# One fused product for turned tokens and gate logits, and a re-ordered start and end of the expert blocks

### What does this kernel compute?

```python
x = layernorm(x + attention(x, W_qkv, W_f, b_f, W_out, b_out))
# attention: q, k -> relu(t @ W_f + b_f); out = q (k^T v) / (q . sum k + 1e-6); out @ W_out + b_out
logits = einsum('bsd,ed->bse', x, gate_w)
topk_probs, topk_idx = top_k(softmax(logits), 2)
h = gelu(x @ w1[expert] + b1[expert]); y = h @ w2[expert] + b2[expert]
x = layernorm(x + sum_k topk_probs[k] * y[k])
```

### Which lines change?

The logits and the transposes of a batch's four tiles become one float32 product per tile, whose moving operand is the identity beside the centred gate weights (136 columns); three tiles' results lie in one bank and the fourth in another. The first norm waits for the scaled logits, and the ranks for the first norm. Block 0's rows are turned ahead of the last two outputs, and its low part is made ahead of the last batch's zT. In the last batch the copy of the second Gram half stands behind both halves of the norm's split; in the other batches it stands between them. The norm chain and the scaled logits of the last batch move behind block 2's low rows. The last two blocks, not only the last, take their second layer and result by halves. The scratch of the late table uses other space.

```diff
@@ TensorE
                 for j in range(TILES):
-                    last = mm(psS_l[:, j, :], zT[:, j * P:(j + 1) * P], gwc[:, :], start=True, stop=True)
-                last.then_inc(l_pe, 1)
-                for j in range(TILES):
-                    last = pe.transpose(psO_z[:, j, :], zT[:, j * P:(j + 1) * P], con("ident"))
+                    last = mm(z_at[j], zT[:, j * P:(j + 1) * P], turn_gate[:, :], start=True, stop=True)
                 last.then_inc(z_pe, 1)
...
                 pe.wait_ge(route, ROUTE_STEPS * o + HOT_AT)
+                pe.wait_ge(x1_done, TILES * (o + 1))
                 mm(psS_c[:, :, :], tri_b[:, :], hot_sum[:, :, :], start=True, stop=False)
...
+                    if b == B and c == CH - 1:
+                        turn_rows(0)
                     if prev and c:
                         output(c - 1)
...
                 if n == 0:
-                    pe.wait_ge(qn_done, CH * B)
+                    pe.wait_ge(qn_done, CH * B - 1)
...
-                    if n == NBLK - 1 and t == 0:
+                    if n >= HALVED and t == 0:
                         last.then_inc(e_half, 1)
...
             for n in range(NBLK + 2):
-                if n < NBLK:
+                if 1 <= n < NBLK:
                     turn_rows(n)
@@ ScalarE
             def first_norm(p):
-                act.wait_ge(ln_step, LN_STEPS * (p + 1))
+                act.wait_ge(route, ROUTE_STEPS * p + 2)
...
-                    for h in range(2):
+                    def gram_copy(h):
                         act.wait_ge(g_pe, 2 * b + h + 1)
                         if h == 0:
                             act.wait_ge(m_pe, 2 * b)
                         hi(gm[:, h * 512:(h + 1) * 512], psG[:, h, :]).then_inc(g_done, 1)
-                        if h == 0 and prev:
-                            fill(p)
-                    act.wait_ge(r_l, b)
-                    for h in range(2):
+
+                    def norm_half(h):
                         half = slice(h * S // 2, (h + 1) * S // 2)
                         act.wait_ge(n_step, N_STEPS * b + 2 + h)
                         hi(r_hi[:, half], rn[:, 1, half]).then_inc(r_h, 1)
                         hi(r_rest[:, half], rn[:, 1, half], scale=con("take")[:, 1:2]).then_inc(r_h, 1)
+
+                    gram_copy(0)
+                    if prev:
+                        fill(p)
+                    act.wait_ge(r_l, b)
+                    norm_half(0)
+                    if b == B - 1:
+                        norm_half(1)
+                    gram_copy(1)
+                    if b < B - 1:
+                        norm_half(1)
@@ VectorE
+            def rows_low(n):
+
+                at = slice(n % 2 * BLK, (n % 2 + 1) * BLK)
+                dve.wait_ge(e_Th, n + 1)
+                dve.scalar_tensor_tensor(xT_lo[:, at], psX2[bank_of(n)], 2.0, xT_hi[:, at].bitcast(F32), ALU.mult, ALU.subtract).then_inc(e_Tl, 1)
...
+                if b == B:
+                    rows_low(0)
                 if prev:
                     dve.wait_ge(o_pe, CH * b)
...
             for n in range(NBLK + 2):
-                if n < NBLK:
-                    at = slice(n % 2 * BLK, (n % 2 + 1) * BLK)
-                    dve.wait_ge(e_Th, n + 1)
-                    dve.scalar_tensor_tensor(xT_lo[:, at], psX2[bank_of(n)], 2.0, xT_hi[:, at].bitcast(F32), ALU.mult, ALU.subtract).then_inc(e_Tl, 1)
-                if 2 <= n <= NBLK:
+                if 1 <= n < NBLK:
+                    rows_low(n)
+                if n == 2:
+                    scale_logits(B - 1)
+                if 2 <= n < HALVED + 2:
                     result(n - 2)
-                if n == NBLK + 1:
+                if n >= HALVED + 2:
                     for c in range(2):
-                        last_result(c)
+                        last_result(n - 2, c)
                 if n == 1:
                     means(B - 1)
-                    scale_logits(B - 1)
                 if n == 2:
                     last_router.pick()
```

More of the change, by code:

```diff
@@ L60 @@
 PAIRED = 8
+HALVED = NBLK - 2
 ROW = D + 4
@@ L162, in program @@
         gw = sb("gw", [P, E])
-        gwc = sb("gwc", [P, E])
+        turn_gate = sb("turn_gate", [P, P + E])
         ones_b = sb("ones_b", [P, P], BF16)
@@ L198, in program @@
         endi = sb("endi", [1, E], I32)
-        past = [sb(f"past{i}", [1, LATE * len(ERAS) * E]) for i in range(2)]
+        past = [sb(f"past{i}", [1, EARLY * 2 * E]) for i in range(2)]
         tab = sb("tab", [1, 3, NBLK])
@@ L208, in program @@
         kT_space = kT[:, :, :].rearrange("p c s -> p (c s)")
+        late_past = [gm[0:1, :], mixed[:, :, :].rearrange("p c d -> p (c d)")[0:1, :]]
         rn_space = rn[:, :, :].rearrange("p a s -> p (a s)")
@@ L228, in program @@
         bankA = [psA[:, i // 2, i % 2 * 512:(i % 2 + 1) * 512] for i in range(4)]
-        psS_l = psS[:, 0:TILES * E].rearrange("p (t e) -> p t e", e=E)
-        psO_z = psO[:, :].rearrange("p (t d) -> p t d", d=D)
+        psO_l = psO[:, 0:(TILES - 1) * (D + E)].rearrange("p (t d) -> p t d", d=D + E)[:, :, D:]
+        z_at = [psO[:, j * (D + E):(j + 1) * (D + E)] for j in range(TILES - 1)] + [psS[:, (2 * TILES + 1) * E:(2 * TILES + 1) * E + D + E]]
         psS_c = psS[:, TILES * E:(2 * TILES + 1) * E].rearrange("p (t e) -> p t e", e=E)
@@ L239, in result_at @@
         def result_at(n, t):
-            return psX2[bank_of(n)][:, 0:D] if n == NBLK - 1 and t else psY2[bank_of(n)][:, t, :]
+            return psX2[bank_of(n)][:, 0:D] if n >= HALVED and t else psY2[bank_of(n)][:, t, :]
         def before(n):
@@ L258, in program @@
             sem(n) for n in ("ksum_done", "ks_done", "n_pe", "n_step", "qn_done", "o_pe", "zT_done"))
-        z_pe, l_pe, c_pe, st_step, ln_step, x1_done, route, exp_done, table = (
-            sem(n) for n in ("z_pe", "l_pe", "c_pe", "st_step", "ln_step", "x1_done", "route", "exp_done", "table"))
+        z_pe, c_pe, st_step, ln_step, x1_done, route, exp_done, table = (
+            sem(n) for n in ("z_pe", "c_pe", "st_step", "ln_step", "x1_done", "route", "exp_done", "table"))
         e_x, e_w, e_out = ([sem(f"{n}{u}") for u in range(ROW_SLOTS)] for n in ("e_x", "e_w", "e_out"))
@@ L279, in program @@
         e_half = sem("e_half")
-        N_STEPS, LN_STEPS, ST_STEPS, ROUTE_STEPS = 3, 12, 2 * TILES, 22
-        TOP_AT, HOT_AT = 10, 13
+        N_STEPS, LN_STEPS, ST_STEPS, ROUTE_STEPS = 3, 12, 2 * TILES, 23
+        TOP_AT, HOT_AT = 11, 14
         class Steps:
@@ L505, in fold_values @@
                     if cc == 2:
-                        pe.wait_ge(gwc_ready, 1)
+                        pe.wait_ge(gwc_ready, 2)
                     if cc == 4:
@@ L672, in attention @@
                     mix(1)
-            for b in range(B + 1):
-                attention(b)
             def turn_rows(n):
@@ L715, in second_layer @@
                         last = mm(result_at(n, t), hT[v][:, c, t * P:(t + 1) * P], w2_all[:, ds(expert * (FC * D) + c * D, D)], start=c == 0, stop=c == FC - 1)
-                    if n == NBLK - 1 and t == 0:
+                    if n >= HALVED and t == 0:
                         last.then_inc(e_half, 1)
                 last.then_inc(e_down, 1)
+            for b in range(B + 1):
+                attention(b)
             for n in range(NBLK + 2):
-                if n < NBLK:
+                if 1 <= n < NBLK:
                     turn_rows(n)
@@ L766, in first_norm @@
             def first_norm(p):
-                act.wait_ge(ln_step, LN_STEPS * (p + 1))
+                act.wait_ge(route, ROUTE_STEPS * p + 2)
                 for j in range(TILES):
-                    act.activation(x1[:, p * TILES + j, :], psO_z[:, j, :], ACT.Identity,
+                    act.activation(x1[:, p * TILES + j, :], z_at[j][:, 0:D], ACT.Identity,
                                    bias=ln[:, 3, j:j + 1], scale=ln[:, 1, j:j + 1]).then_inc(x1_done, 1)
@@ L971, in gone @@
             def gone(cum, n, k):
-                table_ = past[0][:, 0:n * k].rearrange("p (n k) -> p n k", k=k)
+                table_ = (past if n == EARLY else late_past)[0][:, 0:n * k].rearrange("p (n k) -> p n k", k=k)
                 tb(dve.tensor_tensor(table_, cum[:, None, 16:16 + k].broadcast_to([1, n, k]),
@@ L978, in summed @@
             def summed(to, by, n, k):
-                table_, scaled = (past[i][:, 0:n * k].rearrange("p (n k) -> p n k", k=k) for i in range(2))
+                table_, scaled = ((past if n == EARLY else late_past)[i][:, 0:n * k].rearrange("p (n k) -> p n k", k=k) for i in range(2))
                 tb(dve.tensor_tensor(scaled, table_, by[:, None, 0:k].broadcast_to([1, n, k]), ALU.mult))
@@ L1050, in __init__ @@
                 def __init__(self, o):
-                    self.o, self.step = o, Steps(dve, route, ROUTE_STEPS * o + 1)
+                    self.o, self.step = o, Steps(dve, route, ROUTE_STEPS * o + 2)
                 def pick(self):
@@ L1107, in means @@
```

(23 more changed lines are left out.)

### Where does the old version spend its time?

One profiled execution on the slowest core, in us unless ns is written; L12 is line 12 of the kernel. 1 busy time (PEld: TensorE's weight loads), 2 busy tenths in 40 slices (PEclk: granted clock), 3 DMA queues, 4 the chain that ended last, 5 costly groups with the idle time before them and its releaser, 6 DMA issues.

```text
span 453.7 us, 8859 instructions
## 1 busy us (share of the span) xinstructions
PE 426.3 (94%) x2784; PEld 340.6 (75%) x2784; DVE 323.0 (71%) x937; ACT 276.7 (61%) x554; POOL 162.5 (36%) x164
## 2 busy tenths in 40 slices
PE   7899999999999999999999999889999999999940
PEld 6777677677676676676776656479999999999940
DVE  3846968968968968968968998665774434456785
ACT  4755666666667666656756655349555655555565
POOL 3111002332331331431431421055777755555550
PEclk9999999999999999999999999999999999999985
DMA  8990210200200200200100060499696999498534
GB/s 215 315 217 3 75 65 0 95 24 2 94 25 0 95 24 1 94 26 1 72 24 1 25 241 16 143 344 304 173 242 219 284 380 311 134 362 311 180 114 139
DMA packets 40013, 61.16 MB, mean 135 GB/s; under 512 B 6287, under 2 KB 27284, under 8 KB 39840
## 3 DMA queue, kind: packets, MB, share of 16 engines
q1 hardware_dynamic: 30992, 50.00, 35.2%
q0 software_dynamic: 4544, 8.54, 5.4%
q10 hardware_dynamic: 4432, 2.07, 1.5%
HBM read 44.55 MB, written 17.49 MB: 137 GB/s over the span
## 4 chain that ended last, share of the span: by engine, by line
PE 85%; DVE 7%; DMA 3%; ACT 2%; issue 1%; ACTq 1%; POOL 0%; POOLq 0%; DVEq 0%; SPq 0%
PE psO L583 11%; PE psA L473 10%; PE psA L474 10%; PE psA L475 10%; PE psG L715 9%; PE psS L715 6%; PE psA L562 5%; PE psG L473 4%; PE psG L605 3%; PE psG L474 3%; PE psG L475 3%; PE psG L574 3%; PE psA L630 3%; DMA cst<-consts 2%; PE psS L519 1%
## 5 line engine op out<-in xcount | busy, mean ns | idle before, releaser
L433 POOL DMA_INDIRECT expert_rows<-rows,pos x64 | 62.0, 969 | 101.0 <-PE psA L475 65.1
L458 POOL DMA_INDIRECT expert_results<-q_act,kT x56 | 55.3, 988 | 36.7 <-DVE q_act L1237 26.4
L738 ACT ACTIVATE kT<-psA,bf_col 128x512 f32<-128x512 f32 x64 | 44.0, 688 | 34.8 <-PE psA L475 34.4
L583 PE MATMUL psO<-qn,mixed 128*128 128x512 f32 x128 | 64.2, 594 | 0.0
L738 ACT ACTIVATE q_act<-psA,bf_col 128x512 f32<-128x512 f32 x64 | 44.1, 689 | 26.1 <-PE psA L475 25.6
L904 DVE TENSOR_TENSOR k_lo<-psA,k_hi 128x512 fp32r<-128x512 f32 x64 | 43.9, 687 | 8.2 <-ACT k_hi L738 7.8
L715 PE MATMUL psG<-x_raw,q_act 128*128 x384 | 46.9, 275 | 0.2 <-ACT q_act L878 0.2
L1131 DVE TENSOR_TENSOR qn<-q_act,psG 128x512 f32<-128x512 f32 x64 | 42.9, 681 | 5.1 <-PE psG L574 5.0
L715 PEld LDWEIGHTS psG<-x_raw,q_act 128*128 128x128 f32 x384 | 44.9, 192 | 0.6 <-issue 0.6
L562 PEld LDWEIGHTS psA<-cst,kT 128*128 128x128 f32 x256 | 31.3, 140 | 16.0 <-issue 4.6
L738 ACT ACTIVATE k_hi<-psA 128x512 fp32r<-128x512 f32 x64 | 38.3, 598 | 7.3 <-PE psA L562 7.2
(11 more groups left out here) (202 smaller groups left out, 1045.5 us busy)
## 6 DMA issues: line engine op xcount, KB each, us to landing
k_hi<-expert_weights SPq DMA_DIRECT2D x15, 578.0 KB
k_lo<-expert_weights SPq DMA_DIRECT2D x15, 578.0 KB, 5.3
w_more<-expert_weights SPq DMA_DIRECT2D x9, 578.0 KB, 5.2
expert_weights<-w_more SPq DMA_DIRECT2D x8, 512.0 KB, 2.9
kT<-expert_rows SPq DMA_DIRECT2D x28, 132.0 KB, 4.7
w_raw<-w SPq DMA_DIRECT2D x8, 256.0 KB, 3.4
x_raw<-w SPq DMA_DIRECT2D x1, 2048.0 KB, 9.8
x<-expert_results SPq DMA_DIRECT2D x4, 512.0 KB, 5.8
```

The lines of the kernel that those rows point to most:

```text
L433: pool.indirect_dma_start(xs, bass.IndirectOffsetOnAxis(ap=pos_2[o % 2][:, j, k:k + 1], axis=0), rows_2[o % 2][:, j, k, :], None).then_inc ...
L458: pool.indirect_dma_start(ys, bass.IndirectOffsetOnAxis(ap=xrow[r][:, c, D:D + 1].bitcast(I32), axis=0), yrow[u][:, c, :], None, bounds_ch ...
L583: mm(psO[:, :], mixed[:, c, :], qn[:, c % 4, :], start=c == 0, stop=c == CH - 1).then_inc(o_pe, 1)
L738: return act.activation(out_, in_, func, **kw)
```

### How long did it take before?

| | before |
|---|---|
| median of 3 runs | 456.76 us (455.43 to 457.03) |
| the profiled execution | 455.49 us, span 453.7 us |
| granted TensorE clock, mean | 0.983 |
| busy: PE / PEld / DVE / ACT / POOL | 94% / 75% / 71% / 61% / 36% |
| chain that ended last | PE 85%, DVE 7%, DMA 3%, ACT 2% |

### Faster or slower?

Run time went down by 1.5%.

The kernel went from 456.31 to 449.28 us (medians of four runs each), a ratio of 0.985 (95% interval 0.982 to 0.988), 5.4 to 8.0 us less. In the profiled executions the span fell from 453.7 to 447.4 us.

What follows compares the result with a forecast made beforehand. TensorE was taken to bound the kernel almost everywhere. Merged product 2.3 us, passage to the blocks 3.1 and tail 0.4 summed to 5.8 us, from 456.76 to 451.0 us, range 449.2 to 453.4.

Steps and rivals of the forecast that it cites:

- the tail: End of the kernel: by halves, block 37's store starts earlier, until ScalarE's own queue sets the end; 0.4 us less.
- the merged product: Attention batches: four float32 products of 136 columns replace logit products and transposes; 0.33 us less in each of seven, 2.3 us.
- the three waits: Passage to the blocks: TensorE's waits for reciprocals' split, block 0's and block 2's low rows go, nothing replacing them; 3.1 us.
- The way in which the kernel could have got slower: Attention batches: wider products do not overlap, 0.94 us more per batch, 6.6 us in seven, ending about 459.9; slower 0.02.
- The eighth product: The eighth batch's merged product: falls in the block phase, said to count with the passage to the blocks.

### Why was the prediction right?

The kernel was forecast at 451.0 us, between 449.2 and 453.4, and took 449.28 us. The direction and the main terms were right because TensorE's program set the time on the stretches that the change shortens, except the tail, and the time taken out of it was not given back anywhere. The two main causes are the merged product, 2.7 us (with the logits and the transposes as separate products again, and nothing else put back, the kernel took 452.01 us), and the three waits of TensorE at the passage to the expert blocks, 3.5 us (with the three re-orderings there put back alone it took 452.78 us). The tail adds 0.5 us, from one execution of either form. That TensorE bounds the kernel has one more exception: in the last batch the chain of waits runs for 15.6 us along VectorE in both kernels (250.12 to 265.73 us before, 248.62 to 264.24 after). The merged product stands ahead of that stretch, so its gain came through there too.

- The merged product was counted as 0.33 us less in each of seven batches, 2.3 us. It measured 0.36 us per product (1.28 to 0.92), 2.48 us over the seven batches. The pace was taken from the second layer's float32 instructions of 128 columns, 0.111 us each, and held for 136 columns, 0.115 us each. The way in which the kernel could have got slower, products that do not overlap at 0.28 us per instruction, did not happen, although the row of one such instruction shows a length of 0.28 us: the rows of pipelined instructions overlap, and the chain of waits gives the pace.
- The eighth product was to count with the passage to the blocks, but there only the three waits were added up, so its 0.35 us were left out of the sum. They count whether or not the waits are there. With the three re-orderings put back and the merged product kept, the stretch from the spreading of the last norms to block 0's second layer took 15.30 us against 15.66 before, with the waits back at their old size: this product itself starts the chain on VectorE (norm, scaled logits, then block 2's low rows) that TensorE waits for later, so the wait does not swallow the gain.
- The three waits, 0.98, 1.05 and 1.21 us, were counted as 3.1 us and went whole: the stretches around them shrank by 1.03, 1.58 and 1.13 us, of which the middle one holds the eighth product. With the re-orderings undone the waits were there again at 0.97, 1.05 and 1.15 us. The forecast that nothing takes their place held: in the changed kernel TensorE's longest wait from the spreading of the last norms on is 0.55 us, one that stood there before as well (0.54), and from block 1 to block 38 it takes as long as before (127.73 and 127.56 us).
- The norm chain of the last batch, some dozen dependent steps on VectorE, had to move itself. With it alone put back, the wait for block 2's low rows came back at 1.15 us, since VectorE takes its program in order and the chain stood ahead of the row split that TensorE needs next. The page "Perfetto Trace Analysis" of the Trainium skill, under Optimization Strategies, says that where the matmul engine sits idle for other engines one should work on those; the trace agrees: three such waits of 3.2 us were taken away by order alone, and undoing that order cost 3.5 us.
- The tail was counted as 0.4 us, with the reason that ScalarE's queue would set the end after 0.81 us at most. It gave 0.5 us, and the reason held. With the last two blocks by halves the last fetch starts 1.36 us earlier than with the last alone, and in the changed kernel ScalarE's last norm starts at 444.16 us behind its own norms and output DMA, about 1 us after VectorE had the coefficients (443.02 + 0.16 us).

The sum was 5.8 us, and 7.0 us were measured (5.4 to 8.0). The time lies only 0.1 us above the low end of the range, so the range held narrowly; 0.45 of the 1.7 us between forecast and time is the kernel before, whose median went from 456.76 to 456.31 us with a fourth execution. Counted from the first norm product, the two profiled executions differ by 6.92 us, 1.12 more than the sum. Of these 1.12 us, 0.35 are the eighth product, 0.29 the stretches around the three waits (3.39 without the eighth product, counted as 3.1), 0.18 the seven products, 0.13 the tail, and 0.17 the blocks behind block 1, for which nothing was counted and whose cause is open.

The whole spans differ by only 6.3 us, since the changed kernel's first norm product starts 0.62 us later in its profile. The identity's copy beside the gate weights, 1.31 us that the change adds on VectorE in the first batch, is not the reason: the offset is there ahead of it (VectorE's last key split before it starts at 21.23 us against 20.61), and from that split to the norm product both kernels take 12.15 us. In the five profiles of the changed kernel and its variants the first norm product starts anywhere between 32.4 and 33.8 us.

### What carries over to other kernels?

On an engine that never waits, count the time between starts of its instructions, not their listed lengths; here a saving there came through whole. Read each wait's releaser, and ask what stands ahead of that releaser in its own engine's program: here work that could stand later (a norm chain, a copy, the last outputs) stood ahead of a short split that TensorE was waiting for, and swapping them cost no measurable time. When work is shortened ahead of a wait, look at what starts the chain that is waited for: if it is that work itself, as with the eighth product here, the saving counts beside the wait's.

### What did the runs show of the hardware?

A float32 product with a stationary operand (the one loaded into the array) of its own is almost as dear for 8 columns as for 136. Eight instructions of 8 columns took 0.79 us, 0.099 each, and eight of 136 columns 0.92 us, 0.115 each. So 17 times the columns cost 16% more: added to the logits, the turning costs 0.13 us, where the four single-instruction transposes, at 0.12 us each, took 0.49. The Trainium skill, "TensorE: Matmul & The Clock Gate", section "LDWEIGHTS (loading the stationary operand)", gives the time of such a load as the columns over 1.2 in ns, by which 128 columns are an estimated 107 ns. The pace of the 8-column instructions (99 ns) is a little below that and the pace of the 136-column ones (115 ns) a little above. The loads' own rows in the trace are about 190 ns long and overlap, so no run here times a load alone.
